# Softplus rounds set between the chunks that turn u, |z| taken in pieces, and a new sum of y begun two steps late

**Trace summary.** One profiled execution on the slowest core, in us unless ns is written; L12 is line 12 of the kernel. 1 busy time (PEld: TensorE's weight loads), 2 busy tenths in 40 slices (PEclk: granted clock), 3 DMA queues, 4 the chain that ended last, 5 costly groups with the idle time before them and its releaser, 6 DMA issues. The chain is left out here.

```text
span 1593.9 us, 66369 instructions
## 1 busy us (share of the span) xinstructions
PE 1335.9 (84%) x30388; PEld 822.0 (52%) x30388; DVE 1230.6 (77%) x1029; ACT 1008.6 (63%) x1912; POOL 1025.6 (64%) x294
## 2 busy tenths in 40 slices
PE   6997678788987878997887899787889886879998
PEld 5734455454554545455555545445554543435554
DVE  4876198989898999979888998988889994744220
ACT  3448677777768778776777878677777651411222
POOL 0002089899898989988898999889899990000000
PEclk8998879999999999999999999999999996879999
DMA  9243514233333424333342323334232426100111
GB/s 323 97 156 145 170 56 110 68 97 82 81 92 90 100 76 104 79 79 88 92 101 76 94 75 94 86 87 108 76 93 62 123 82 231 57 0 35 40 40 45
DMA packets 73478, 151.12 MB, mean 95 GB/s; under 512 B 33238, under 2 KB 41942, under 8 KB 72816
## 3 DMA queue, kind: packets, MB, share of 16 engines
q1 hardware_dynamic: 73200, 146.88, 32.1%
HBM read 101.76 MB, written 32.51 MB: 84 GB/s over the span
## 5 line engine op out<-in xcount | busy, mean ns | idle before, releaser
L1215 POOL TENSOR_TENSOR s_h<-s_h,s_crow 128x2048 f32<-128x2048 f32 (+1 forms) x256 | 880.2, 3469 | 158.0 <-DVE s_h L1180 157.8
L1180 DVE TENSOR_TENSOR_SCAN s_h<-s_a,s_pb 128x1024 f32<-128x1024 f32 x384 | 864.8, 2276 | 136.2 <-PE s_pb L1008 100.4
L1008 PE MATMUL s_pb<-k_area,m_dtut 64*64 64x64 f32 x24576 | 472.4, 224 | 162.5 <-DVE s_h L1180 109.3
L1008 PEld LDWEIGHTS s_pb<-k_area,m_dtut 64*64 64x64 f32 x24576 | 428.1, 138 | 338.8 <-issue 156.0
L1049 PE MATMUL s_py<-s_h,k_eye 64*64 64x512 f32 x3072 | 422.8, 604 | 15.8 <-issue 7.9
L288 ACT ACTIVATE k_area<-k_mask,m_bt 128x64 f32<-128x64 f32 x992 | 274.0, 338 | 0.0
L1106 ACT ACTIVATE s_a<-m_dup,m_aneg 128x1024 f32<-128x1024 f32 x192 | 219.4, 1143 | 23.8 <-DVE s_h L1180 23.6
L203 POOL TENSOR_TENSOR k_area<-m_bt,k_mask 128x2048 f32<-128x2048 f32 x33 | 145.0, 4395 | 128.9 <-ACT m_bt L266 128.9
L1106 ACT ACTIVATE s_a<-y_y,m_aneg 128x1024 f32<-128x1024 f32 x192 | 218.4, 1138 | 10.5 <-DVE s_h L1180 10.3
L266 ACT COPY y_y<-m_pm 128x384 f32<-128x384 f32 (+1 forms) x96 | 49.2, 513 | 105.6 <-PE m_pm L223 94.3
L1049 PEld LDWEIGHTS s_py<-s_h,k_eye 64*64 64x64 f32 x3072 | 92.3, 137 | 35.6 <-issue 26.1
(11 more groups left out here) (188 smaller groups left out, 1207.2 us busy)
## 6 DMA issues: line engine op xcount, KB each, us to landing
s_crow<-scratch_xd SPq DMA_DIRECT2D x256, 256.0 KB, 4.1
k_area<-in_x_dram SPq DMA_DIRECT2D x4, 1536.0 KB, 8.4
scratch_xt<-y_y SPq DMA_DIRECT2D x4, 1536.0 KB, 8.8
y_y<-y_y SPq DMA_DIRECT2D x24, 256.0 KB, 3.3
m_dup<-m_dup SPq DMA_DIRECT2D x24, 256.0 KB, 4.4
out_dram<-t_out SPq DMA_DIRECT2D x32, 192.0 KB, 1.9
k_area<-scratch_xt SPq DMA_DIRECT2D x3, 1536.0 KB, 6.8
scratch_xd<-h_dbl SPq DMA_DIRECT2D x8, 512.0 KB, 2.6
```

Source lines behind the costliest of these rows:

```text
L1008: mm = pe.matmul(pb[par * HALF:(par + 1) * HALF, step % 2, r * BANK + blk:(r + 1) * BANK:BLK], dtut[here, u % 2, blk, g * HALF:(g + 1) * H ...
L1180: nc.vector.tensor_tensor_scan(h[:, step % (TRIPLES * CG), f], a[:, step % RING, f], pb[:, step % 2, f], 0.0, ALU.mult, ALU.add).then_inc( ...
L1215: nc.gpsimd.tensor_tensor(here, here, c.unsqueeze(1).broadcast_to([P, groups.stop - groups.start, L]), ALU.mult).then_inc(hc_ready, 1)
```

**Timings so far.**

| what | value |
|---|---|
| time, median of 3 runs (lowest to highest) | 1595.9 us (1592.46 to 1596.4) |
| profiled execution: its own time / its span | 1595.67 us / 1593.9 us |
| busy over the span: TensorE, VectorE, ScalarE, GpSimd | 84%, 77%, 63%, 64% |
| first to last scan (L1180) | starts 188.5 to 1304.6 us |
| scan on VectorE, L1180, x384 | 864.8 us, 2276 ns each |
| GpSimd times C, L1215, x256 | 880.2 us, 3469 ns each |
| decay on ScalarE, L1106, 2 x 192 | 219.4 + 218.4 us, 1143 and 1138 ns each |
| logarithm on ScalarE, L1092, x45 | 26.8 us, 596 ns each |
| copies of chunks on ScalarE, L266 (128x384), x96 | 49.2 us, 513 ns each |

**Task.**

```python
dts, Bs, Cs = jnp.split(x_dbl, [R, R + N], axis=2)
dts = jnp.einsum('bkrl,kdr->bkdl', dts, dt_projs_w)
dts = jax.nn.softplus(dts + dt_projs_b[None, :, :, None])
As = -jnp.exp(A_logs).reshape(K, DI, N)          # K = 4 directions, DI = 192, N = 16

def step(h, inp):
    u_t, d_t, B_t, C_t = inp
    dA = jnp.exp(d_t[..., None] * As)
    h = h * dA + (d_t * u_t)[..., None] * B_t[:, :, None, :]
    y = jnp.einsum('bkcn,bkn->bkc', h, C_t)
    return (h, y)
...
y = out_y[:, 0] + inv_y[:, 0] + wh_y + invwh_y
```

**Patch.** The chunks that turn u move from slots 5, 6, 7, 8 to 5, 7, 10, 13, and the softplus rounds of all units from slots 9, 11, 13 to 7, 10, 13 (VectorE's passes behind the scans of slots 7, 8, 10, 11, 13 and 14). Since both use `m_pm`, a chunk of u now waits for the round ahead of it, and a logarithm for the chunk ahead of it. Behind the copy of each z chunk ScalarE takes the absolute value of that chunk straight from PSUM, instead of one pass over all of z at slot 4; the exponential and the 1 + e pass move one slot earlier. In units where a new sum of y begins, its first addition is issued at slot 9 instead of 8, and the sums have caught up at slot 13 instead of 9. The six `carry` pieces (the half sum brought in again) spread over other slots, and the load of u for the skip moves from n == 5 to n == 6.

```diff
--- before.py
+++ after.py
@@ -43,8 +43,9 @@
 CROWS = 3
 TRIPLES = 4
 LAG = 7
-CAUGHT_UP = 9
-CARRIED = 6
+BEHIND = {LAG: 1, LAG + 1: 2, LAG + 2: 2, LAG + 3: 1, LAG + 4: 1, LAG + 5: 1}
+CARRIES = {(2, 11): 0, (2, 12): 1, (2, 14): 2, (2, 15): 3, (3, 8): 4, (3, 11): 5}
+ROUND_AT = (7, 10, 13)
 ROUNDS = 3
 AHEAD = 2
 LN2 = 0.693147
@@ -93,7 +94,7 @@
 
 def chunk_slot(what, i):
 
-    return {"Z": 0, "BT": 4, "UT": 5, "DUP": 16}[what] + i
+    return {"Z": (0, 1, 2, 3), "BT": (4,), "UT": (5, 7, 10, 13), "DUP": (16, 17, 18, 19)}[what][i]
 
 
 def u_load(b, what):
@@ -226,6 +227,8 @@
             for blk in range(BLK):
                 mm = pe.transpose(pm[:, blk * N:(blk + 1) * N], tokens(rows[PR:PR + N], blk), eye[PR:PR + N, PR:PR + N])
         if what == "UT":
+            if u and i:
+                need(pe, self.dt_ready, ROUNDS * u + i - 1)
             pe.wait_ge(self.shared["u_in"], 16 * 3 * (u_load(b, ("flat", "turned")[o]) + 1))
             for lh in range(2):
                 part = slice(lh * HALF, (lh + 1) * HALF)
@@ -263,7 +266,11 @@
             if i < 2:
                 nc.scalar.copy(self.dup[u % 2][HALF:P, 1, cols], pm[HALF:P])
             dst, src = self.dup[u % 2][0:HALF, 0 if i < 2 else 2, cols], pm[0:HALF]
-        nc.scalar.copy(dst, src).then_inc(self.chunk_taken, 1)
+        if what == "Z" and u:
+            nc.scalar.copy(dst, src)
+            nc.scalar.activation(self.ez[:, 2 * DI * i:2 * DI * (i + 1)], src, ACT.Abs).then_inc(self.chunk_taken, 1)
+        else:
+            nc.scalar.copy(dst, src).then_inc(self.chunk_taken, 1)
 
     def exponent(self, act, u, part):
 
@@ -272,7 +279,10 @@
             act.wait_ge(self.chunk_taken, CHUNK[u, "Z", 3] + 1)
             nc.scalar.activation(ez, zs, ACT.Abs).then_inc(self.abs_ready, 1)
         if part == 1:
-            act.wait_ge(self.abs_ready, u + 1)
+            if u:
+                act.wait_ge(self.chunk_taken, CHUNK[u, "Z", 3] + 1)
+            else:
+                act.wait_ge(self.abs_ready, 1)
             nc.scalar.activation(ez, ez, ACT.Exp, scale=-1.0).then_inc(self.exp_ready, 1)
         if part == 2:
             act.wait_ge(self.exp_ready, u + 1)
@@ -980,7 +990,7 @@
                     if n == 6 and u == LAST_U:
                         sp.wait_ge(norm.yt_done, TT)
                         sp.dma_start(norm.sz.rearrange("p t b c -> p t (b c)"), d["sz"][0]).then_inc(norm.sz_in, 16)
-                    if n == 5 and s == 1 and o == 0:
+                    if n == 6 and s == 1 and o == 0:
                         sp.wait_ge(chunk_done, CHUNK[u + 1, "UT", 3] + 1)
                         load_u(sp, d, keep, shared, b, "skip")
                     if n == 6 and u + 1 < UNITS:
@@ -1010,10 +1020,9 @@
                                            start=True, stop=True)
                 mm.then_inc(b_row, 1)
 
-            def carry(b, piece):
-
-                first = CG * NP * 4 * b + CG * NP * 2
-                pe.wait_ge(y_added, first + CAUGHT_UP + 2 + piece - LAG)
+            def carry(b, piece, made):
+
+                pe.wait_ge(y_added, made)
                 if piece < 4:
                     q, w = halves()[piece // 2], piece % 2
                     mm = pe.matmul(py[:, q].rearrange("p (w h) -> p w h", h=HW)[:, w * HW // 4:(w + 1) * HW // 4], eye[:],
@@ -1026,7 +1035,7 @@
                         mm = pe.matmul(py2[x * HALF:(x + 1) * HALF].rearrange("p (w h) -> p w h", h=HW)[:, :, lh * HW // 2:(lh + 1) * HW // 2],
                                        eye[here, here], y2[here].rearrange("p (h w) -> p w h", w=HW)[:, cols], start=False, stop=False)
                 mm.then_inc(y_carried, 1)
-                pe.wait_ge(y_carried, CARRIED * b + piece + 1)
+                pe.wait_ge(y_carried, len(CARRIES) * b + piece + 1)
 
             def add_y(n, part):
 
@@ -1049,26 +1058,20 @@
                         mm = pe.matmul(dst, eye[here, here], src, start=opens, stop=closes)
                 mm.then_inc(y_added, 1)
 
-            def sums(u, i):
-
-                at = u * STEPS + i - LAG
+            def summed(u, i):
+
                 held = u > 0 and u % 2 == 0
-                if at < 0 or held and i == LAG:
-                    return []
-                if held and LAG < i < CAUGHT_UP:
-                    return [at - 1]
-                if held and i == CAUGHT_UP:
-                    return [at - 1, at]
-                return [at]
+                return max(0, u * STEPS + i + 1 - LAG - (BEHIND.get(i, 0) if held else 0))
 
             for u in range(UNITS):
                 for i in range(STEPS):
                     step = u * STEPS + i
                     spread_b(u, i)
-                    for summed in sums(u, i):
-                        add_y(summed // CG, summed % CG)
-                    if u % 4 == 2 and CAUGHT_UP < i <= CAUGHT_UP + CARRIED:
-                        carry(u // 4, i - CAUGHT_UP - 1)
+                    made = summed(u, i)
+                    for at in range(summed(u, i - 1), made):
+                        add_y(at // CG, at % CG)
+                    if (u % 4, i) in CARRIES:
+                        carry(u // 4, CARRIES[u % 4, i], made)
                     if u + 1 < UNITS:
                         for what in chunks_of(u + 1):
                             if chunk_slot(*what) == i:
@@ -1087,7 +1090,7 @@
         def _(act):
             def logarithm(u, r):
                 act.wait_ge(exp_ready, u + 1)
-                act.wait_ge(chunk_taken, CHUNK[u, "DUP", 0])
+                act.wait_ge(chunk_taken, CHUNK[u, "BT", 0] + 1 + (r + 2 if u % 2 == 0 else 0))
                 need(act, dt_ready, ROUNDS * u + r)
                 nc.scalar.activation(pm[:], ez[:, round_cols(r)], ACT.Ln, bias=1.0).then_inc(ln_ready, 1)
 
@@ -1107,7 +1110,7 @@
 
             def take_y(b):
                 act.wait_ge(y_added, CG * NP * 4 * (b + 1))
-                act.wait_ge(y_carried, CARRIED * (b + 1))
+                act.wait_ge(y_carried, len(CARRIES) * (b + 1))
                 nc.scalar.copy(y01[:].rearrange("p (h w) -> p h w", w=HW), py[:].rearrange("p (w h) -> p h w", h=HW)).then_inc(y_taken, 1)
                 nc.scalar.copy(y2[:].rearrange("p (h w) -> p h w", w=HW // 2), py2[:].rearrange("p (w h) -> p h w", h=HW)).then_inc(y_taken, 1)
 
@@ -1126,10 +1129,10 @@
                         for what in chunks_of(u + 1):
                             if chunk_slot(*what) == i:
                                 m.take_chunk(act, u + 1, *what)
-                        if 4 <= i < 7:
-                            m.exponent(act, u + 1, i - 4)
-                        if i in (9, 11, 13):
-                            logarithm(u + 1, (i - 9) // 2)
+                        if 4 <= i < 6:
+                            m.exponent(act, u + 1, i - 3)
+                        if i in ROUND_AT:
+                            logarithm(u + 1, ROUND_AT.index(i))
                         if 6 <= i < 18:
                             m.build_rows(act, u + 1, 0, share(i - 6), share(i - 5))
                         if i >= 18:
@@ -1187,9 +1190,10 @@
                     if i == 6 and s == 0 and o == 1:
                         take_y(b)
                     if u + 1 < UNITS:
-                        if 9 <= i < 15:
-                            softplus(u + 1, (i - 9) // 2, (i - 9) % 2 * 2)
-                            softplus(u + 1, (i - 9) // 2, (i - 9) % 2 * 2 + 1)
+                        for r, at in enumerate(ROUND_AT):
+                            if at <= i < at + 2:
+                                softplus(u + 1, r, 2 * (i - at))
+                                softplus(u + 1, r, 2 * (i - at) + 1)
                         if i == 15:
                             m.times_u(dve, u + 1)
                     if u == LAST_U and i == 0:
```

**Predicted.** VectorE was taken to set the scan stage's pace, its idle time being what can be won. Gains of 13, 7 and 2 us, about 22, less some 2 gave 20 us: 1576 us, range 1567 to 1588.

**Outcome.** The kernel needs nearly the same time, 0.46% less.

| | before | after |
|---|---|---|
| time, median of 13 runs (lowest to highest) | 1595.9 us (1588.54 to 1607.26) | 1588.56 us (1582.04 to 1595.89) |
| ratio after / before, 95% interval | | 0.9954 (0.9934 to 0.9974) |
| profiled execution: its own time / its span | 1595.67 / 1593.9 us | 1595.89 / 1594.1 us |

The kernel became faster by 7.3 us (0.0046 x 1596; by the interval 4 to 11 us), against 20 us forecast. One thing has to be known to read the profile after: the profiled execution is the slowest of the 13, 7.3 us over their median, while the one of before lies at its median. The two spans are therefore equal, and the stage has to be compared wait by wait.

What follows compares the result with a forecast made beforehand.

Steps and rivals of the forecast that it cites:

- The waits for TensorE in the units that turn u: Scans beside chunks of u: three of four 0.77 us waits go, 2.3 us in each of 7 units.
- The logarithm, now behind the copy of a chunk: Slot 7, units that turn u: VectorE waits 0.3 to 0.7 us once, leaving 13 us gain in 7 units.
- In units 4, 8 and 12, where ScalarE takes y: Late scan (0.97 us) and first softplus pass (2.07 us): most of this goes, 2.5 us x 3 = 7 us.
- A later sum: Units 2, 6, 10 and 14, where VectorE's take of y holds TensorE up: perhaps 0.5 us each, 2 us saved.
- Some 2 us would be given back: Scan stage: scans that come sooner meet GpSimd, nearly as full as VectorE, costing some 2 us of the gain.
- strongest way to the other side: Slots 7, 10, 13: every logarithm 1.2 us late, 54 us against 22 saved, 1628 us; chance of slower 0.04.

**Why the prediction was wrong.**

The direction and the place of the gain were right, the size was not: 20 us were forecast, with 1567 us as the low and 1588 us as the high end, and 1588.56 us were measured. Step by step:

- **The waits for TensorE in the units that turn u would go, 2.3 us in each of 7 units, 16 us.** Right. The idle time of VectorE ahead of the scans of slots 7 to 9 in these units went from 16.3 to 0 us. With chunks and softplus rounds put back to their old slots alone, 20.5 us stand there again (4.3 us of it because a piece of the half sum now falls into the same slot as a chunk in three units). The times bear it out only weakly: that kernel was 4.6 +- 5.0 us slower than the changed one.
- **The logarithm, now behind the copy of a chunk, would cost 0.3 to 0.7 us once in each of these units, some 3.5 us.** Too small by a factor of nearly two: it is 0.95 us in each, 6.7 us. The sum had taken the copy and the logarithm as if ScalarE stood ready; it was inside a decay of 1.14 us when the chunk was complete, and began the copy 0.5 us later, as the trace of such a unit shows.
- **In units 4, 8 and 12, where ScalarE takes y, most of the waits would go, 2.5 us in each, 7 us (2.5 x 3 is 7.5).** This is the step that failed, by 5.4 us the largest miss of the sum. They were 8.3 us before (0.97, 0.97 and 0.84 us ahead of a scan, 1.72, 2.07 and 1.73 us for the logarithm) and 6.7 us after. Taking the absolute value out of slot 4 freed 1.5 us of ScalarE's time, but the logarithm also moved two slots closer to the two copies of y, 1.47 us, that ScalarE makes ahead of it. With the chunks and rounds at their old slots and the rest of the change kept, these waits are 4.5 us, so the closer place gave 2.2 us back. With the two copies set behind the logarithm the waits of the changed kernel fell by 4.0 us and its ratio to the kernel before from 0.9954 to 0.9913 (0.9884 to 0.9942), 6.6 +- 5.6 us.
- **A later sum would save 2 us in the other even units.** It saved nothing that the profile shows: VectorE has no such wait there before the change. With the sum alone put back to its old place the kernel measured 0.9932 (0.9906 to 0.9958) of the kernel before, no slower than with the later sum.
- **Some 2 us would be given back.** By the waits the change should be worth 16.3 - 6.7 + 1.6 = 11.2 us, and 7.3 us (4 to 11) were measured: about 4 us are missing. In the profiled execution the idle time at the units' ends and starts is 5.7 us more than before, 5.1 us of it at the start of unit 13 alone, where TensorE stopped once and then ran at half its clock. But that is the slowest of 13 executions, and in five of the six variants of the changed kernel this idle time is 2 to 5 us, in one 8 us, less than before. Where the 4 us went is open; the times' uncertainty nearly covers them. TensorE's mean granted clock is lower after the change, 0.943 against 0.949; whether that has a part in it no run tells.

The main cause of the measured outcome: in the units that turn u VectorE no longer waits for TensorE's chunks (16.3 us), and 40% of this comes back at once as waits for ScalarE's logarithm (6.7 us); those in units 4, 8 and 12, which were to go, stayed (6.7 of 8.3 us). That ScalarE's queue ahead of slot 7 is on the path that sets the time is shown by one run best: with the absolute value as one pass of 1.50 us in slot 4 again, and the exponential and 1 + e passes a slot later, the waits for the logarithm grew by 17.9 us and the time by 16.5 +- 5.6 us. The prediction's strongest way to the other side, every logarithm 1.2 us late, named the right mechanism, but 10 of the 45 logarithms are late and not all.

**What to carry to other kernels.**

When a step moves closer to what it depends on, add up the queue of every engine in between in program order, with the instruction that is running when the data come, and not only the operations of the dependency itself: a busy share of 63% on ScalarE said nothing about the three slots that mattered. A wait that an edit takes away on one engine is a gain only as far as the next engine's chain is shorter; the first instruction behind the wait tells how far. And before shifting an operation of VectorE by a slot, look at what GpSimd starts within a microsecond of it: with all softplus passes one slot later a multiplication of 1.73 us took 4.74 us in the mean, and the kernel 1649.07 us.

**What the runs showed of the hardware.**

**Two multiplications of SBUF tensors, one by VectorE and one by GpSimd, did not run side by side: the one that started first ran at its full speed and the other waited for its end.** A multiplication by VectorE of two tensors in SBUF (128x1536 f32) took 1.73 us when it started 0.05 us ahead of a GpSimd multiplication, which then took 5.17 us; with all softplus passes one slot later GpSimd started first and took 3.63 us, and VectorE 4.51 us. The sums agree: GpSimd's 3.63 us from 909.97 end at 913.60, and VectorE's end, 915.21, is 1.61 us later. The waiting is shown as busy time of the instruction, not as idle time ahead of it: only the mean length of the group (4740 ns against 1732 ns) gives it away. The Trainium skill, SBUF — State Buffer, section "Who interferes with whom", says that a VectorE instruction with two SBUF inputs contends with a GpSimd instruction that reads SBUF, and that "Issue order, not op shape, decides who blocks." The traces agree in both orders. VectorE's scans, with one of their inputs in PSUM, kept 2.28 us beside GpSimd's work throughout.

**TensorE's clock fell behind an idle stretch and cost nothing there.** In unit 8 of the changed kernel TensorE had no work for 3.86 us; its granted clock was 0.50 in the stretch from 776 to 780 us and 0.72 in the one behind, and the same matmuls took 1.98 instead of 1.16 us:

```profile
771.35 1.16 PE L1018 MATMUL s_pb<-k_area,m_dtut 64*64 64x64 f32 x64 [1.02 <-DVE s_h L1183]
...
777.24 1.98 PE L1018 MATMUL s_pb<-k_area,m_dtut 64*64 64x64 f32 x64 [3.86 <-DVE s_h L1183]
```

As TensorE had slack in these slots, VectorE did not wait for it. At the start of a unit, where TensorE is the slower engine, such a fall is paid for. TensorE and then VectorE after the change, start of unit 13:

```profile
1094.55 1.16 PE L1018 MATMUL s_pb<-k_area,m_dtut 64*64 64x64 f32 x64
1095.51 1.05 PE L1058 MATMUL s_py<-s_h,k_eye 64*64 64x512 f32 x4
1098.50 1.08 PE L1058 MATMUL s_py<-s_h,k_eye 64*64 64x512 f32 x4 [1.94 <-issue]
...
1100.94 1.99 PE L1018 MATMUL s_pb<-k_area,m_dtut 64*64 64x64 f32 x64
...
1103.00 2.29 DVE L1183 TENSOR_TENSOR_SCAN s_h<-s_a,s_pb 128x1024 f32<-128x1024 f32 x1 [4.24 <-PE s_pb L1018]
1108.19 2.29 DVE L1183 TENSOR_TENSOR_SCAN s_h<-s_a,s_pb 128x1024 f32<-128x1024 f32 x1 [2.91 <-PE s_pb L1018]
```

TensorE stops for 1.94 us in the middle of a sum, waiting for nothing that the profile shows, and from 1100 to 1106 us its granted clock is 0.50. The scans of slots 1, 2 and 3 start 4.24, 2.91 and 1.42 us late; in the profile of the kernel before, where TensorE stopped for 1.36 us there and the clock did not fall, they were 2.48, 0.51 and 0.51 us late. Such stops stand where one unit passes into the next in most units, in both kernels; what they are no run here tells. They differ between the kernels' profiled executions, and may be a part of the spread of 14 us between runs of one kernel. The granted clock goes with that spread: of 27 executions of the kernel before, the nine fastest had 0.952 in the mean and the nine slowest 0.947. Which of the two brings the other about, or whether the stops bring about both, is not shown.
